# Two adaptive-norm layers on one core: in the first attention, a divisor by logarithm and exponential on ScalarE, and the whole turns of two chunks' angles rounded on ScalarE

## The edit

The reciprocal of a square root on VectorE goes away: ScalarE takes ln of the sum (scaled by 2^-16) and exp of minus half of it, and `gated` multiplies by 2^-8 in the product that it made already. For chunks 2 and 3 ScalarE makes the whole turns in five instructions (`rounds`) into a buffer laid over the modulation weights, and VectorE makes the fraction in one instruction per angle instead of three steps. The fraction then has the other sign, which the sine's scale takes back. Two constant columns are set at the start.

```diff
+        turns = arena_a[:, 0:M0 * CW].rearrange("p (m t) -> p m t", m=M0)
...
+            def rounds(c):
+
+                act.wait_ge(xv_ready, c + 1)
+                if c == NC - 1:
+                    act.wait_ge(phi_ready, c)
+                to = turns
+                for m in range(M0):
+                    step(a(to[:, m, :], xv[:, c % 2, :], ACT.Identity, bias=up_col, scale=theta_n[:, m:m + 1]))
+                settle()
+                a(to, to, ACT.Identity, bias=down_col).then_inc(round_ready, 1)
...
-                step(a(phi[:, c % 2], phi[:, c % 2], ACT.Sin, scale=-TURN))
+                step(a(phi[:, c % 2], phi[:, c % 2], ACT.Sin, scale=-TURN if c < 2 else TURN))
...
             def root(c):
                 act.wait_ge(q_ready, c + 1)
-                a(ssq, ssq, ACT.Sqrt).then_inc(rt_ready, 1)
+                nc.scalar.preload_act_table_set("natural_log_exp_and_others")
+                step(a(ssq, ssq, ACT.Ln, scale=2.0 ** -16))
+                settle()
+                a(fac[:, 0, :], ssq, ACT.Exp, scale=-0.5).then_inc(rt_ready, 1)
...
             for c in range(NC):
                 if c + 2 < NC:
                     values(c + 2)
+                    rounds(c + 2)
                 if 1 <= c < NC - 1:
                     trig(c + 1)
...
             def front(c):
...
+                dve.wait_ge(round_ready, c - 1)
+                dve.wait_ge(num_ready, 2 * M0 * (c - 1))
                 for m in range(M0):
-                    step(v.tensor_scalar(phi[:, b, m, :], xv[:, b, :], theta_n[:, m:m + 1], None, ALU.mult))
-                settle()
-                chain(v.tensor_scalar(ang[:, b], phi[:, b], ROUND, -ROUND, ALU.add, ALU.add))
-                v.tensor_tensor(phi[:, b], ang[:, b], phi[:, b], ALU.subtract).then_inc(phi_ready, 1)
+                    last = v.scalar_tensor_tensor(phi[:, b, m, :], xv[:, b, :], theta_n[:, m:m + 1], turns[:, m, :],
+                                                  ALU.mult, ALU.subtract)
+                    if m < M0 - 1:
+                        step(last)
+                last.then_inc(phi_ready, 1)
...
                 dve.wait_ge(rt_ready, c + 1)
-                chain(v.reciprocal(fac[:, 0, :], ssq))
                 dve.wait_ge(gate_ready, c + 1)
-                chain(v.tensor_tensor(fac[:, 1, :], fac[:, 0, :], gate[:, chunk(c)], ALU.mult))
+                chain(v.scalar_tensor_tensor(fac[:, 1, :], fac[:, 0, :], 2.0 ** -8, gate[:, chunk(c)],
+                                             ALU.mult, ALU.mult))
```

More of the change, by code:

```diff
@@ L202, in adaln_two_layers @@
         wmod = take([2, 6 * D])
-        scb = take([2, P])
         win = take([2 * D + K0])
         wcv = take([TAPS, 2 * D + K0])
+        turns = arena_a[:, 0:M0 * CW].rearrange("p (m t) -> p m t", m=M0)
+        scb = take([2, P])
         wfold = take([TAPS, 3, P])
@@ L332, in adaln_two_layers @@
         dl_max = sem("dl_max")
-        dl_exp = sem("dl_exp")
+        round_ready = sem("round_ready")
         bd_ready = sem("bd_ready")
@@ L524, in adaln_two_layers @@
         gcol = tiny[:, 40:44]
+        up_col, down_col = tiny[:, 47:48], tiny[:, 48:49]
         nscale = sb("nscale", [P, 2, M0])
@@ L1479, in _ @@
             act.wait_ge(dl_max, 1)
-            a(dexp, dlog, ACT.Exp, bias=dmax, scale=1.0, accum_out=dsum).then_inc(dl_exp, 1)
+            a(dexp, dlog, ACT.Exp, bias=dmax, scale=1.0, accum_out=dsum).then_inc(slope_e, 1)
             spread0(2)
@@ L1500, in _ @@
             gates(1)
+            act.wait_ge(dl_max, 2)
             for c in range(NC):
@@ L1784, in _ @@
             step(v.memset(ones_w[:, :], 1.0))
+            step(v.memset(up_col, ROUND))
+            step(v.memset(down_col, -ROUND))
             chain(v.memset(nsc, HALF_PI))
@@ L1804, in _ @@
             chain(v.tensor_tensor(tc("ssb"), tc("bs"), tc("ss"), ALU.mult))
+            v.tensor_copy(tiny[:, 49:50], up_col).then_inc(dl_max, 1)
             def front(c):
                 b = c % 2
-                dve.wait_ge(xv_ready, c + 1)
-                if c >= 2:
-                    dve.wait_ge(num_ready, 2 * M0 * (c - 1))
-                for m in range(M0):
-                    step(v.tensor_scalar(phi[:, b, m, :], xv[:, b, :], theta_n[:, m:m + 1], None, ALU.mult))
-                settle()
-                chain(v.tensor_scalar(ang[:, b], phi[:, b], ROUND, -ROUND, ALU.add, ALU.add))
-                v.tensor_tensor(phi[:, b], ang[:, b], phi[:, b], ALU.subtract).then_inc(phi_ready, 1)
+                if c < 2:
+                    dve.wait_ge(xv_ready, c + 1)
+                    for m in range(M0):
+                        step(v.tensor_scalar(phi[:, b, m, :], xv[:, b, :], theta_n[:, m:m + 1], None, ALU.mult))
+                    settle()
+                    chain(v.tensor_scalar(ang[:, b], phi[:, b], ROUND, -ROUND, ALU.add, ALU.add))
+                    v.tensor_tensor(phi[:, b], ang[:, b], phi[:, b], ALU.subtract).then_inc(phi_ready, 1)
+                    return
+                dve.wait_ge(round_ready, c - 1)
+                dve.wait_ge(num_ready, 2 * M0 * (c - 1))
+                for m in range(M0):
+                    last = v.scalar_tensor_tensor(phi[:, b, m, :], xv[:, b, :], theta_n[:, m:m + 1], turns[:, m, :],
[3 more added lines that the diff above has]
+                last.then_inc(phi_ready, 1)
             def weights(c):
@@ L1900, in _ @@
             front(1)
-            dve.wait_ge(dl_exp, 1)
+            dve.wait_ge(slope_e, 2)
             chain(v.reciprocal(dsum, dsum))
```

## What the kernel has to compute

```python
z = causal_conv4(x @ W_in) + b_conv          # value | gate | score columns
x5 = z[..., :128][..., None]
x_gate = silu(z[..., 128:256])
p_w = exp(clip(score_scale * s_raw, -20, 20)) * time_w
phi = x5 * theta                             # 4 angles per feature
poly = w[0] + w[1] * x5 - w[2] * x5 ** 2
num_re = cumsum(p_w * poly * cos(phi)); num_im = cumsum(p_w * poly * sin(phi))
den = cumsum(p_w)
re, im = num_re / max(den, 1e-4), num_im / max(den, 1e-4)
mean_sq = (sum(re ** 2) + sum(im ** 2)) / (2 * H * M)
rsq = rsqrt(mean_sq + 1e-5)
y = (re * rsq * norm_scale) @ W_re + (im * rsq * norm_scale) @ W_im
out = (y * x_gate) @ W_out
```

## Where the time went without the edit

| what | value |
|---|---|
| median of three runs | 1177.11 us |
| profiled execution: its time, its span | 1173.12 us, 1171.4 us |
| whole span: TensorE, VectorE, ScalarE busy | 92%, 78%, 63% |
| ScalarE 128x2048 with a per-partition bias (L1443) | 2.00 us |
| ScalarE 128x512 from SBUF (L1466 each, L1456) | 0.62 us, 0.63 us |
| ScalarE table load (L1436, L1456) | 1.28 us |
| VectorE SCALAR_TENSOR_TENSOR 128x512 (L1857) | 0.69 us |
| back of the fourth chunk: first product starts | 126.47 us |
| first attention's last gated product (L1869) | 158.64 us |

### One profiled run, no edit

One profiled execution on the slowest core, in us unless ns is written; L12 is line 12 of the kernel. 1 busy time (PEld: TensorE's weight loads), 2 busy tenths in 40 slices (PEclk: granted clock), 3 DMA queues, 4 the chain that ended last, 5 costly groups with the idle time before them and its releaser, 6 DMA issues.

```text
span 1171.4 us, 18331 instructions
## 1 busy us (share of the span) xinstructions
PE 1079.9 (92%) x5731; PEld 598.9 (51%) x5731; DVE 916.0 (78%) x1791; ACT 736.0 (63%) x1087; POOL 247.8 (21%) x287
## 2 busy tenths in 40 slices
PE   7897768999999898999999999999979999999998
PEld 5333353677777543332222222223336888888886
DVE  6999987556555666999999999988537888888875
ACT  4654226787888524456667667778756666666664
POOL 0000010798999442511011110111120000000000
PEclk9998889999999999999999999999988999999999
DMA  6000010999987422320000000000001311011001
GB/s 181 1 0 1 0 50 18 210 215 206 198 196 160 115 40 55 79 72 3 2 1 2 1 2 1 1 3 1 2 1 36 129 63 50 23 54 63 0 1 36
DMA packets 40206, 66.58 MB, mean 57 GB/s; under 512 B 14778, under 2 KB 31322, under 8 KB 34778
## 3 DMA queue, kind: packets, MB, share of 16 engines
q1 hardware_dynamic: 40130, 65.56, 23.5%
HBM read 62.30 MB, written 3.11 MB: 56 GB/s over the span
## 4 chain that ended last, share of the span: by engine, by line
PE 60%; DVE 27%; ACT 5%; issue 5%; POOL 2%; DMA 0%; DVEq 0%; POOLq 0%; SPq 0%; ACTq 0%
PE ps L1042 10%; PE ps L1044 10%; PE ps L1043 10%; PE ps L1269 9%; DVE arena_b L2114 8%; PE ps L1205 7%; DVE arena_b L1849 3%; PE ps L1252 3%; PE ps L836 2%; POOL parts L775 2%; PE ps L1218 2%; DVE arena_b L2039 1%; DVE arena_b L2121 1%; DVE arena_b L1865 1%; ACT arena_b L1621 1%
## 5 line engine op out<-in xcount | busy, mean ns | idle before, releaser
L1621 ACT ACTIVATE arena_b<-ps 128x1024 f32<-128x1024 f32 (+3 forms) x320 | 272.9, 894 | 136.3 <-PE ps L1252 134.7
L1042 PE MATMUL ps<-parts 128*128 128x512 f32 x640 | 252.4, 394 | 10.1 <-POOL parts L775 7.6
L1043 PE MATMUL ps<-parts 128*128 128x512 f32 x640 | 249.3, 389 | 0.0
L1044 PE MATMUL ps<-parts 128*128 128x512 f32 x640 | 249.2, 389 | 0.0
L2114 DVE TENSOR_REDUCE arena_b<-ps 128x1 f32<-128x512 f32 x384 | 237.8, 682 | 7.2 <-PE ps L1205 5.8
L1205 PE MATMUL ps<-arena_a 48*128 48x128 bf16 (+5 forms) x832 | 185.0, 310 | 18.1 <-DVE arena_b L2114 9.6
L775 POOL TENSOR_TENSOR parts<-arena_b,parts 128x512 fp32r<-128x512 f32 x128 | 166.7, 1312 | 63.6 <-ACT parts L1554 59.0
L1205 PEld LDWEIGHTS ps<-arena_a 48*128 48x128 bf16 (+1 forms) x832 | 60.2, 94 | 204.9 <-DVE arena_b L2114 132.5
L1269 PE MATMUL ps<-arena_b 128*32 128x512 f32 (+3 forms) x1280 | 151.9, 547 | 1.2 <-POOL arena_b L819 0.6
L2039 DVE SCALAR_TENSOR_TENSOR arena_b<-ps,arena_a 128x512 f32<-128x512 f32 x128 | 87.0, 688 | 78.1 <-PE ps L1044 77.7
L1042 PEld LDWEIGHTS ps<-parts 128*128 128x128 f32 x640 | 120.1, 188 | 47.3 <-POOL parts L775 19.2
(11 more groups left out here) (294 smaller groups left out, 1125.7 us busy)
## 6 DMA issues: line engine op xcount, KB each, us to landing
arena_a<-root_weights SPq DMA_DIRECT2D x60, 512.0 KB, 6.7
arena_b<-expert_weights SPq DMA_DIRECT2D x7, 1024.0 KB, 6.5
arena_a<-q_parts SPq DMA_DIRECT2D x36, 64.0 KB
wslot<-in_L_ffn_up_w SPq DMA_DIRECT2D x8, 256.0 KB, 6.7
wslot<-in_L_ffn_down_w SPq DMA_DIRECT2D x8, 256.0 KB, 7.1
wslot<-in_L_ffn_w_gate SPq DMA_DIRECT2D x8, 256.0 KB, 2.8
wslot<-in_L_ffn_w_up SPq DMA_DIRECT2D x8, 256.0 KB, 3.1
wslot<-in_L_ffn_w_down SPq DMA_DIRECT2D x8, 256.0 KB, 4.0
```

The source lines that it names most:

```text
L1042: mm(bank, w(0), x(0), start=start, stop=False)
L1043: mm(bank, w(0), x(1), start=False, stop=False)
L1044: return mm(bank, w(1), x(0), start=False, stop=stop)
L1621: a(probs[:, s % 2, 2 * pair:2 * pair + 2, off:CW], ps[:, 2 + 2 * pair:4 + 2 * pair, off:CW], ACT.Exp, scale=scale).then_inc(p2_exp, 1)
```

## Forecast, written ahead of the run

VectorE, busy almost without a gap from about 63 to 150 us, was taken as the path; 18.4 - 3 - 1.3, about 14, less up to 2 for table loads, gave 13 us: 1164.3 us, range 1160.5 to 1169.5.

## Timing with the edit

Faster: a run takes 1.1% less time than it did.

The changed kernel takes 1164.36 us, the median of four runs (1162.45 to 1167.09), against 1177.65 us for the kernel before beside it (1175.29 to 1178.36). The ratio is 0.9892, with a 95% interval of 0.9864 to 0.9921: faster by between 9 and 16 us.

The account below looks back on a forecast made before the run.

Parts of the forecast that it names:

- What VectorE loses: First attention, VectorE: four reciprocals (13.4 us) leave and the fronts of chunks 2 and 3 shrink (5.0 us), together 18.4 us.
- The first divisor: Chunk 3's whole turns delay ScalarE: divisor ready at about 95.2 us, VectorE asks at 92.2, 3 us lost.
- the whole turns of a chunk: ScalarE's added rounding work for chunks 2 and 3, put at about 4.4 us a chunk.
- later chunks find ScalarE early enough: After the first divisor's 3 us wait, ScalarE was claimed to be early enough for later chunks; no size given.
- the last two roots: Last two chunks wait directly for ScalarE: 1.3 us more, and up to 1.28 us each if the table loads anew.
- The feared side: All ScalarE additions land on the path and TensorE's clock falls below 0.83: about 1181 us; slower by over 0.3%, chance 0.03.

## Afterwards

### Why the prediction was right, and where its sum was off

**Main cause.** The kernel became faster because VectorE, which runs almost without a gap through the first attention of the kernel before (98.02 of the 100 us from 47 to 147 us), lost 18.6 us of work and got back 7.2 us of waiting. Most of it is the divisor: with the divisor alone on ScalarE (logarithm and exponential) the stretch from the first product to the last gated product went from 111.84 to 102.35 us and the kernel took 1166.45 us; with the rounding of chunks 2 and 3 alone it went to 109.38 us and the kernel took 1173.87 us, against 1178.24 us before. With both it is 100.55 us and the kernel takes 1164.36 us, against 1177.65 us for the kernel before in the runs beside it.

**What VectorE loses** was forecast as four reciprocals of 3.34 us and two fronts from 5.2 to 2.75 us, 18.4 us. Measured: 18.6. An instruction's row in the trace before, with the overlap of its neighbours, was enough for that.

**The first divisor**, forecast to be ready at about 95.2 us while VectorE asks at 92.2, with 3 us lost, was ready at 95.83 us and cost 3.15 us; 0.4 us of the later time is a later start of that execution. The order of ScalarE's list gave it: five instructions of whole turns ahead of the sine, the sine ahead of the squares, the squares ahead of the root. One term in it was too small: the whole turns of a chunk were put at 4.4 us and took 4.9, with 0.80 us for each of the four 128x512 instructions. The squares behind them made up for most of that, as they no longer had to wait for VectorE (0.33 us before). The step "later chunks find ScalarE early enough" held for the second gate, which did not wait. But the margin was thin, since VectorE asked at 117.0 us for what was ready at 116.37. In the execution without the last two table loads, 16 matmuls ahead of that gate ran at a granted clock of 0.70 instead of 0.82, and there VectorE waited 0.81 us.

**Mis-sized: the last two roots.** The forecast took 1.3 us for the second function in these two and "up to 2" for table loads, of which its sum of 13 us counted half. It left open whether the loads would run, though the edit writes one into every root and two of them are 2.6 us. VectorE waits there directly for ScalarE, and the load runs both times, although the table is in place: the waits rose from 0.72 and 0.69 to 2.81 and 2.64 us, 4.0 us instead of some 2.3. With the load left out in these two roots the waits were 1.39 and 1.35 us, so the loads cost 1.4 and 1.3 us, 2.7 together where the sum had counted 1. The load stands behind the wait for the sum of squares in ScalarE's list, so ScalarE did it after the sum came, though it had been idle for 7.49 us ahead of the last one. The Trainium skill, in "ScalarE: Activation LUTs", section "What ACT_TABLE_LOAD costs", puts a switch to a different set at a load of about 1283 ns and a drain of about 1380 ns. This case agrees with the load (1283 ns) but not with the drain: at the first root, where the table does change, the squares end at 93.23 us, the load starts at 93.25 and the logarithm at 94.54, and the two loads that were taken out gave 1.42 and 1.29 us. The same page, in "Table sets: the hidden batching unit", says that logarithm and exponential share one set; the trace agrees, as no load lies between them.

**The sum and the median.** The traces give 11.3 us for the attention's stretch, not the 13 us of the forecast, and the profiled spans differ by 10.5 us. The medians differ by 13.3 us. That the forecast of 1164.3 us met the measured 1164.36 so closely is luck: its sum was 1.7 us too large, and the medians lie 2 us further apart than the stretch accounts for. Those 2 us don't show in the two profiled executions, which take the same time behind the attention (996.3 and 996.4 us from the first expert layer's sigmoid to the end). Runs of one kernel differ by several us, in the main with the granted clock: of the 13 runs of the kernel before, the one at 0.966 took 1179.74 us and those at 0.976 took 1173.1 to 1173.6; the four of the changed kernel took 1162.45 and 1162.68 us at 0.980, 1166.04 and 1167.09 us at 0.975 and 0.976. The mean clock doesn't settle a single run, though: two runs with the whole turns of chunk 2 alone beside the divisor took 1161.81 and 1165.95 us, both at 0.979. The fastest of each, before and changed, 1173.10 and 1162.45, are 10.7 us apart, which fits the stretch. Whether the change also helps the clock over the whole span is open: no run here holds the clock still.

**The feared side**, all of ScalarE's additions on the path and a lower clock (1181 us), did not come; over the stretch the granted clock was 0.92, where it had been 0.88. The five instructions of chunk 2's whole turns fitted into idle time, from 52.60 to 57.5 us. Those of chunk 3 did land on the path, so much so that giving them back to VectorE made the stretch 0.7 us shorter (99.84 us): they save 2.5 us on VectorE and cost a wait of 3.2.

### What to carry to other kernels

When work moves from an engine without gaps to one with idle time, look where in the second engine's list it stands: work placed ahead of something that the first engine waits for is paid again there, and here five instructions that saved VectorE 2.5 us cost it a wait of 3.2. Add the sum chunk by chunk, with the time at which each result is asked for and the time at which it is ready, not from busy shares. And a table load written by hand belongs only where the table really changes: here two that were not needed cost 2.7 us. Writing it ahead of the wait was not tried.

### What the runs showed of the hardware that was not expected

A written load of a table that is already in place takes its full 1.28 us again, and it keeps to its place behind the wait (the last one started at 144.41 us, after 7.49 us of idle time). An automatic load, one that the program doesn't write, went ahead of the wait instead: the one at 95.85 us ended before ScalarE's idle time of 6.48 us for the gates of the last chunk began, and so cost VectorE nothing.

The clock that TensorE is granted differs between profiled executions where the program is the same, and the path feels it well away from the change. From the sigmoid's table load of the first expert layer to the next load of ScalarE, the changed kernel took 18.96 us at a granted clock of 1.00 (windows with length, busy times, clock, DMA):

```profile
164.48:183.44 18.96, 15.73 (x39) 6.47 (x38) 16.95 (x114) 12.85 (x23) 0.00 (x0) 1.00 0.00 0
```

and the changed kernel without the table load in its last two roots, which is the same program there, took 20.41 us at 0.85:

```profile
163.68:184.09 20.41, 18.83 (x43) 8.07 (x42) 18.37 (x115) 13.07 (x22) 0.00 (x0) 0.85 0.00 0
```

That is 1.45 us. The norm ahead of the second expert layer took 19.49 and 19.55 us at 0.83 in the kernel before and the changed kernel, but 20.95 to 21.10 us at 0.79 and 0.80 in the four kernels of the experiments. Behind the sigmoid's table load the kernel with the fewer loads took 999.8 us in all, the other three of the experiments 998.3 to 998.6, and the kernel before and the changed kernel 996.3 and 996.4. With one trace of each kernel it stays open what sets this. The profiled span of the kernel with the fewer loads was thus 2.6 us longer than that of the changed kernel (1163.5 against 1160.9 us), though its stretch in the attention was 1.8 us shorter. For an effect of 2 us a fixed stretch in the trace is the better ruler than the whole time.
